# A chain of eight attention and feed-forward stages on one core: hardware loops of the first two stages written out

## What was changed

In nine places, the loops of five engines in the first attention and of four in the spiking stage, `with engine.Fori(...) as i` becomes a Python `for`. The program then holds the body eight times (seven times for the loads of SyncE, four times in the spiking stage), with `i` a number: wait values and addresses are constants. The instructions in each body, their order, their waits and their signals stay. The loops of all later stages stay `Fori`.

```diff
@@ attn_sp
-        with sp.Fori(0, NCH - 1) as i:
+        for i in range(NCH - 1):

             sp.wait_ge(pe_s.sem, pe_s.at("attn", i, "v11"))
             load_ctx(i + 1)
@@ attn_pe
-        with pe.Fori(0, NCH) as i:
+        for i in range(NCH):
             PE, ACTS, DVE, POOL = after(st, i)
             done = signals(pe_s, st)
@@ attn_act
-        with act.Fori(0, NCH) as i:
+        for i in range(NCH):
@@ attn_pool
-        with pool.Fori(0, NCH) as i:
+        for i in range(NCH):
@@ attn_dve
-        with dve.Fori(0, NCH) as i:
+        for i in range(NCH):
@@ spike_pe
-        with pe.Fori(0, NCH // 2) as i:
+        for i in range(NCH // 2):
             def chunk(lane):
@@ spike_act
-        with act.Fori(0, NCH // 2) as i:
+        for i in range(NCH // 2):
@@ spike_pool
-        with pool.Fori(0, NCH // 2) as i:
+        for i in range(NCH // 2):
@@ spike_dve
-        with dve.Fori(0, NCH // 2) as i:
+        for i in range(NCH // 2):
```

## The program it belongs to

```python
def _L0_xattn_ref(q, k, v, Wq, bq, Wk, bk, Wv, bv, Wu, bu):
    qh = (q @ Wq + bq).reshape(B, S, HEADS, HK).transpose(0, 2, 1, 3)   # 16 heads of 64
    kh = (k @ Wk + bk).reshape(B, S, HEADS, HK).transpose(0, 2, 1, 3)
    vh = (v @ Wv + bv).reshape(B, S, HEADS, HV).transpose(0, 2, 1, 3)
    scores = jnp.einsum('bhqd,bhkd->bhqk', qh, kh) / jnp.sqrt(jnp.asarray(HK, qh.dtype))
    attn = jax.nn.softmax(scores, axis=-1)
    out = jnp.einsum('bhqk,bhkd->bhqd', attn, vh)
    return out.transpose(0, 2, 1, 3).reshape(B, S, HEADS * HV) @ Wu + bu

def _L0_ffn_ref(inputs_embeds, enc_w, enc_b, s2c_w, s2c_b, r_w1, r_b1, r_w2, r_b2, ...):
    spikes = jax.nn.sigmoid(inputs_embeds @ enc_w + enc_b)
    cont = spikes.reshape(b * s, -1) @ s2c_w + s2c_b
    rh = jax.nn.relu(cont @ r_w1 + r_b1)
    probs = jax.nn.softmax(rh @ r_w2 + r_b2, axis=-1)                   # 8 experts, best 2
    ...
    eh = jax.nn.relu(jnp.einsum('nd,edh->neh', cont, e_w1) + e_b1)
    eo = jnp.einsum('neh,ehd->ned', eh, e_w2) + e_b2
    moe_out = jnp.einsum('ned,ne->nd', eo, comb)
    rates = jax.nn.sigmoid(moe_out @ c2s_w + c2s_b)
    dec = jax.nn.sigmoid(rates.reshape(b, s, -1) @ dec_w + dec_b)
    ...                                                                 # layer norm of dec

x = x + _L0_xattn_ref(_layernorm(x), ctx_1024, ctx_1024, ...)
x = x + _L0_ffn_ref(_layernorm(x), ...)
...                       # recurrent layer, 64-expert layer, mLSTM, 1.58-bit layer, multi-query attention, low-rank layer
```

## Baseline

| | |
|---|---|
| time, median of 3 runs | 2756.9 us (2759.25, 2756.9, 2545.01) |
| profiled execution: time, span | 2541.62 us, 2539.8 us |
| mean granted clock of TensorE | 0.861 |
| busy, whole span: PE, PEld, DVE, ACT, POOL | 74%, 56%, 41%, 27%, 23% |
| first attention | 20 to 424 us of the span |
| spiking stage | 424 to 716 us of the span |

### Its profile

The page is one execution under the profiler, slowest core; times in us unless marked ns, Lnnn a source line. Parts: engine busy times, 40 slices in busy tenths (PEclk is TensorE's granted clock), DMA queues, the critical chain, the costliest instruction groups (busy, mean ns, idle before and its releaser), DMA issues.

```text
span 2539.8 us, 35695 instructions
## 1 busy us (share of the span) xinstructions
PE 1883.1 (74%) x10646; PEld 1424.4 (56%) x10646; DVE 1052.7 (41%) x2807; ACT 696.5 (27%) x2187; POOL 588.2 (23%) x680
## 2 busy tenths in 40 slices
PE   6888887778757999954314777535878887887878
PEld 5666666667645777743203455323666666665666
DVE  3445443443433000055441111135666766666432
ACT  2233323222223100131101222111433433343345
POOL 1212221000000000026676666501111112112111
PEclk8999999788878999966657998855988998998899
DMA  3000010000002000010204777540000000000000
GB/s 110 4 4 8 5 60 34 1 0 0 0 25 84 0 0 0 0 62 13 83 1 102 208 203 197 126 148 22 14 3 15 15 1 15 15 5 2 3 1 33
DMA packets 83249, 102.84 MB, mean 40 GB/s; under 512 B 25824, under 2 KB 71776, under 8 KB 82400
## 3 DMA queue, kind: packets, MB, share of 16 engines
q1 hardware_dynamic: 66320, 84.44, 10.3%
q0 software_dynamic: 16864, 17.71, 3.9%
HBM read 84.56 MB, written 17.76 MB: 40 GB/s over the span
## 4 chain that ended last, share of the span: by engine, by line
PE 38%; issue 32%; DMA 10%; POOL 8%; DVE 7%; ACT 3%; DVEq 0%; POOLq 0%; SPq 0%; ACTq 0%
PE bank L409 5%; PE bank L1001 4%; PE bank L1008 4%; POOL slot_table L1454 4%; DMA space<-normalised_rows,gather_rows 4%; DMA routed_sum<-space,scatter_rows 3%; PE bank L415 3%; POOL space L2271 2%; PE bank L402 1%; PE bank L977 1%; PE bank L1389 1%; PE bank L2041 1%; PE bank L425 1%; PE bank L996 1%; PE bank L2027 1%
## 5 line engine op out<-in xcount | busy, mean ns | idle before, releaser
L2271 POOL TENSOR_TENSOR space<-space 128x512 f32<-128x512 f32 x64 | 66.5, 1039 | 413.1 <-DVE space L2526 412.7
L1454 POOL DMA_INDIRECT slot_table<-space x128 | 133.8, 1046 | 90.7 <-issue 39.3
L1001 PEld LDWEIGHTS bank<-space,w_even 128*128 128x128 f32 x1024 | 123.9, 191 | 39.2 <-DVE space L1138 39.2
L265 POOL TENSOR_TENSOR rstd<-veps,mhalf 128x2 f32 (+1 forms) x41 | 28.5, 700 | 463.6 <-DVE veps L252 444.8
L2183 ACT ACTIVATE space<-space 128x128 f32<-128x128 f32 x256 | 99.3, 390 | 130.2 <-DVE space L2522 130.1
L1001 PE MATMUL bank<-space,w_even 128*128 128x16 f32 x1024 | 133.3, 262 | 0.5 <-DVE space L1138 0.5
L1008 PE MATMUL bank<-zrow 128*128 128x512 bf16 x504 | 129.4, 379 | 0.0
L2027 PE MATMUL bank<-xnT,w_even 128*128 128x256 f32 x512 | 127.9, 394 | 0.0
L530 ACT ACTIVATE space<-bank,space 128x128 f32<-128x128 f32 x256 | 89.9, 378 | 120.8 <-DVE space L599 120.8
L1138 DVE TENSOR_TENSOR space<-space 128x32 f32 (+1 forms) x127 | 24.4, 192 | 234.7 <-ACT space L1074 234.7
L1507 POOL DMA_INDIRECT routed_sum<-space,scatter_rows x64 | 102.4, 1600 | 46.2 <-ACT space L1436 19.7
(11 more groups left out here) (361 smaller groups left out, 4421.3 us busy)
## 6 DMA issues: line engine op xcount, KB each, us to landing
space<-in_w_gate_up SPq DMA_DIRECT2D x32, 768.0 KB, 4.6
space<-in_w_down SPq DMA_DIRECT2D x32, 256.0 KB, 5.1
ctxT<-in_ctxT SPq DMA_DIRECT2D x24, 256.0 KB, 2.7
w_even<-in_w_mqa SPq DMA_DIRECT2D x1, 5380.0 KB, 17.4
routed_sum<-zrow SPq DMA_DIRECT2D x2, 2176.0 KB, 11.6
space<-in_w_down SPq DMA_DIRECT2D x32, 128.0 KB, 5.5
space<-routed_sum SPq DMA_DIRECT2D x16, 256.0 KB, 3.4
w_odd<-in_w_spike SPq DMA_DIRECT2D x1, 3253.0 KB, 12.2
```

Of the source, the lines that this page charges most:

```text
L1001: last = nc.tensor.matmul(bk[:, m * B:(m + 1) * B], wa[:, k, m * P:(m + 1) * P], z[:, k, :], start=False, stop=m == KD - 1 and k == KD - 1 ...
L1454: pool.indirect_dma_start(table[:, :], bass.IndirectOffsetOnAxis(ap=slot[lane][:, b, k:k + 1], axis=0), rows_w[lane][:, b, k, :], None).th ...
L2271: nc.gpsimd.tensor_tensor(prob4[:, t % 4], prob4[:, t % 4], sm4[:, 2, t % 4, :].unsqueeze(2).to_broadcast([P, FAN, P]), ALU.mult).then_inc ...
```

## On the chip

The edit cost 7.6% of the run time.

| | before | after |
|---|---|---|
| ten timed executions, us | 2535.95 to 2545.01 (five) and 2755.72 to 2759.64 (five) | 2723.25 to 2739.1 |
| median, us | 2650.37 | 2732.62 |
| profiled execution, us | 2541.62 | 2733.58 |
| mean granted clock in it | 0.861 | 0.790 |

The ratio, taken against the five faster executions of before alone, is 1.0756, 95% interval [1.0733, 1.0779]: slower. The five slower ones, near 2758 us, lie above everything that the kernel after showed: against them the kernel after is about 26 us, or 1%, faster. So the two levels of time are the subject here.

A forecast was written before the change was run, and what follows sets the result against it. TensorE was taken to pace the first attention, and TensorE work plus engine hand-overs the spiking stage. Border gains and code fetching summed to -3 to +15 us, likely near -2; the median was predicted at 2755 us, range 2530 to 2775.

The forecast's parts named there:

- The gain at the loop borders: First attention and spiking stage: at most 0.2 us at seven attention borders, 0.5 us at three spiking ones, about 3 us together.
- the sum: Both changed stages: border gains and code fetching together change the time by -3 to +15 us, most likely near -2.
- The fetching of the added code: Written-out passes of the first attention and spiking stage: code run once must be fetched, costing nothing to 2 us a pass.
- The forecast's way to a slower kernel: First attention: TensorE waits for code some 8 us in each of seven added passes, 56 us, giving about 2813 us.
- within 2%: Whole kernel: time within 2% of before, chance 0.86, against 0.05 for faster and 0.09 for slower by over 2%.

## Afterwards

### Why the prediction was wrong

**The main cause of the measured outcome.** The recurrent layer behind the changed stages runs 128 serial steps that are TensorE work from end to end. In the profiled execution of the kernel before it ran at a granted clock of 1.00 and took 251.0 us from first to last tanh; in the kernel after the clock fell to 0.50 in the second step, stayed there to the end, and it took 464.3 us. These 213.3 us are more than the whole difference of the two spans, 192.0 us; the rest of the kernel became 21.3 us shorter. With 12 zero matmuls put in at the entry and six of them instead of four in each step, the kernel with loops took 2594.03 us and the one with the loops written out 2564.31 us, all eight executions with a mean clock of 0.859 to 0.867: once the clock is held, the written-out kernel is 1.1% faster. At the lower clock it is faster too: its ten executions lie about 26 us below the five slower ones of the kernel before.

**The gain at the loop borders, forecast at about 3 us.** The sign was right and the size too small. TensorE did cross the attention's loop border without a gap, before and after, but the sum looked at borders only. At the end of the changed stages the kernel after is 9.9 us ahead. Of that, 3.9 us were there at the end of the attention's first pass (68.1 instead of 72.0 us), and nothing ties them to the change: the clock was 0.87 in that pass before and 0.93 after, and over all nine traces the pass ends at 69.6 to 72.0 us with loops and at 68.1 to 72.0 us without, at 72.0 us in the kernel with the attention alone written out. The seven passes behind it took 342.4 to 342.5 us in all five traces in which the attention is written out and 344.4 to 346.1 us in the four in which it is a loop, so 0.3 to 0.5 us a pass. The spiking stage gave 2.3 us. No run separates jumps, register work and table loads there; ScalarE's table loads of 1.28 us at the normalising line fell from 20 to 9 in the whole kernel, and whether any of them lies on the path was not tested. Another 12.1 us were gained behind the recurrence, in stages whose code is the same.

**The fetching of the added code, forecast at nothing to 2 us a pass.** Right in that nothing was seen: the passes got shorter, with 0.25 MB more through the instruction queues. The forecast's way to a slower kernel, TensorE out of code for some 8 us in each added attention pass, did not happen. (Its sum ends at +15 us; ten added passes at 2 us less the 3 us gained make +17, which changes nothing here.)

**The step that failed: what the change does to the stages behind it.** The sum, -3 to +15 us, has terms from the two changed stages only. It put the recurrent layer's clock at nothing, with no reason given, and the layer took 213.3 us more. The profile before had a sign of it. In its 40 slices TensorE is busy at 0.9 or more in the four slices of the recurrence, with a clock of 0.9 or more (digit 9 in both rows), by matmuls on zeros that the kernel issues for no other end than to stay busy:

```profile
PE   6888887778757999954314777535878887887878
...
PEclk8999999788878999966657998855988998998899
```

And the executions before took 2545 and 2757 us. The gap between the two levels, 212 us, is the same as 126 steps by the 1.69 us that one loses at the lower clock; an execution of 2748.01 us of the loop kernel, with two small operations of ScalarE added, does have 464.3 us in the recurrence. The forecast took the two levels as given, as a spread to be covered by a wide range, and did not ask which stage has them. That its range of 2530 to 2775 us held the median of 2732.62 us is owed to that width and not to the sum; "within 2%", at a chance of 0.86, was wrong.

**What tips it.** In the kernel after the clock fell within 4 us of the entry of the recurrence, where TensorE had just been idle for 1.27 us. That gap alone does not decide: the execution of before that kept its clock has the same 1.27 us. Nor does the length of the first step, which is 0.3 us longer in the kernel after: with the attention alone written out it was as short as in before, and the clock fell all the same. Filling the gap with 12 zero matmuls brought three of four executions of the written-out kernel to 2519 to 2526 us; a pause with TensorE idle, which starts the recurrence about as late, brought none of four, on another chip. Two small operations of ScalarE in the first step of the loop kernel, which delayed it by no more than 0.1 us, came with 2533 and 2552 us in two of four, on the chip of the fill, where the kernel before had none of seven. So the fill probably helps; that it does, and why the clock falls in one execution and not in the next, is not shown. The page "TensorE: Matmul & The Clock Gate" of the Trainium skill, in its Part 1 on the HAM clock gate, says that the array runs at half rate by default, that activity releases the throttle, and that the window in which activity is watched runs freely and is not reset when a kernel starts. The traces agree with two levels, 1.00 and 0.50, and with an outcome that differs between executions of the same program; they add that a TensorE which the profile counts as busy 463.9 of 464.3 us can stay at the lower one.

**What stays open.** Whether writing out the loops changes the odds. The kernel before kept the higher clock, by its times, in 6 of 24 executions (five of ten in the comparison, none of seven and one of seven on two other occasions), the kernel after in none of ten. With the attention's loops alone written out it was none of four, with the spiking stage's alone none of four, but the kernel before had none of seven on that chip. In the comparison alone, five fast executions dealt at random over the twenty would all fall to the kernel before about once in 62 times; at the rate of 6 in 24, none of ten comes up about once in 18 times (0.75 to the tenth power). The rate of before itself moved between occasions. So it is shown that the loss is the clock of the recurrence; that the change makes this loss likelier fits the counts and is not shown.

### What to carry to other kernels

When a kernel has two levels of time, find the stage that has them before costing any change: compare the granted clock by stretch, and see whether the gap is a count of steps times the loss of one. The serial stage here, kept at the higher clock by filler, came out at either clock in executions of the same program, so a change ahead of it can be credited or blamed for what is a draw. Compare such variants with more filler first (here 12 matmuls at the entry and two more a step, which cost 44 us in the recurrence), or split the spans by stage, or compare executions at the same level. A loop border with no gap doesn't mean that a hardware loop is free: here the pass without it was 0.3 to 0.5 us shorter. And a gain between one pair of traces needs others beside it: half of the attention's 7.6 us came in a first pass whose end varies by 3.9 us between traces.

### What the runs showed that was not expected

- Busy in the profile does not tell the clock: the step was busy throughout at both levels, and once at 0.50 it did not come back for the rest of the 128 steps.
- With a useless addition, 12 zero matmuls (2.7 us) in the gap at the entry, three of four executions lay 220 to 226 us below the fourth.
- A stretch of equal work in the same stage can have either clock too: 128 matmuls of the spiking stage took 14.48 us in the kernel before, 25.14 us with loops, fill and six zero matmuls a step, and 25.08 us with the attention alone written out, where the granted clock was 0.55.
- The multi-query attention near the end, from its first to its last residual add (L2557), took 591.8 to 592.3 us in all four traces in which the first attention is a loop, and 581.3 to 585.2 us in all five in which it is written out, although its own code is the same and its mean clock is 0.92 in the kernels before and after. Why was not found.
